# Mamba's products of u and B: two vector instructions of 512 columns become one of 1024, and its PSUM banks are renumbered

## The chip, the cores and the metric

The kernel runs on one core of a Trainium2 chip. The metric is the device time of one execution in microseconds (us). Three runs of the kernel before gave 3101.04, 3102.86 and 3115.13 us; their median is 3102.86 us. PE is the matrix engine, DVE the vector engine, ACT the scalar engine, POOL the GpSimd engine, SP the engine that here only issues DMAs. Each works through its own list of instructions in order and meets the others at semaphores.

## The reference, cut to what matters

Four batches of 1024 tokens with 128 channels go through a mixture-of-experts layer, a Mamba layer (forward and backward in time), the mixture again, a ternary layer, an attention layer and the ternary layer again. The change lies in the Mamba layer alone:

```python
def _selective_scan(x, dt, Bm, Cm, A, D):
    dA = jnp.exp(dt[..., None] * A)
    dBx = (dt * x)[..., None] * Bm[:, :, None, :]

    def step(h, inputs):
        dA_t, dBx_t, C_t = inputs
        h = dA_t * h + dBx_t
        y = jnp.einsum('bdn,bn->bd', h, C_t)
        return (h, y)
    ...
    return jnp.swapaxes(ys, 0, 1) + x * D[None, None, :]
```

Here x has 256 inner channels and the state has 16 entries for each channel. The inner channels lie on 128 partitions in two halves. The product dBx needs, for each of the 16 state entries, u = dt * x of both halves and one row of B, the same for every channel.

## The kernel before, in words

The Mamba layer is cut into 16 blocks of 512 tokens (b = 0 to 15): for each batch two chunks forward, then the same two chunks backward. `place(b)` gives batch, direction and chunk. In a block, v = 0 to 15 counts the state entries; Q = 16 b + v numbers the rows of B through the whole layer, and G = 2 Q + h the pairs of a row and a half h.

For each Q the engines do the following. PE copies row Q of B to all 128 partitions with one matrix product against a selecting matrix and leaves it in one of three PSUM banks, `Bp` (function `rows`, L1322). DVE multiplies u of a half with it (L1619): the product of half 0 goes to one of two other banks, `bx`, that of half 1 overwrites the row in its bank. DVE then runs the recurrence over the 512 tokens with one scan instruction for each half (function `scan`, L1596). ACT makes the decays dA for the scans three entries ahead (L1514). POOL multiplies each finished state with C (L1728), which SP has broadcast by DMA, and PE adds the results up in PSUM (function `add_y`, L1388). A block that is the second chunk of a direction carries on from the first one's last state; its scans name `a_H` among their inputs.

DVE takes product G before scan G-1, so that a scan never waits for the product just ahead of it: product, scan, product, scan, all through the layer. The one exception is the start of block 1, where scan 31 stands ahead of product 32.

The row of Q goes to a bank that row Q-3 has left, so PE holds it until scan 2Q-5 (the second half of Q-3) is done: the `wait(pe, s_scan, 2 * (Q - BRING) + 2)` of `rows`. On PE's list row v+2 stands at step v, ahead of the other work of that step (`o_use`: the projections x, z, xp, dt of later blocks) and ahead of `add_y(v - 1)`. A step with an x projection has twelve more matrix products (L1340 to L1342). The first `add_y` of a block opens the accumulation (L1378, and L1380 in the backward blocks) and, in blocks with b % 4 of 1 or 2, waits until ACT has copied the block before out of PSUM (`drain_y`, L1521).

The product u = dt * x for block b+1 is POOL's (L1741), the second half of it at v = 13 (14 in the blocks with b % 4 of 3) of block b. DVE waits for it ahead of the first product of each block.

Of the kernel before, what the change touches and what calls it, by code (L numbers as in the profile page):

```python
# [10 lines left out]
ALU = mybir.AluOpType  # L11
AX = mybir.AxisListType.X

P = 128
# [3 lines left out]
BLK = 512  # L18
# [5 lines left out]
def wait(eng, sem, value):  # L24

    if not isinstance(value, int) or value > 0:
        eng.wait_ge(sem, value)
# [18 lines left out]
class Phase:  # L46
# [5 lines left out]
    def sb(self, name, shape, dt=F32):  # L52
        return self.ctx.enter_context(self.nc.sbuf_tensor(f"{self.tag}_{name}", shape, dt))
# [4 lines left out]
    def sem(self, name):  # L58
        s = self.ctx.enter_context(self.nc.semaphore(f"{self.tag}_{name}"))
        self.sems.append(s)  # L60
        return s
# [1071 lines left out]
def mamba(nc, tag, x, ident, w, back):  # L1133

    NS = 16
    DBC = 2 * 2 * NS
    DBL = DBC + 8
    HALF = 2
# [4 lines left out]
    UB = NS * HALF  # L1143
    NB = 2 * NCH * NBATCH
# [3 lines left out]
    BRING = 3  # L1148
    LEAD = 3

    def place(b):

        return b // 4, (0, 0, 1, 1)[b % 4], (0, 1, 1, 0)[b % 4]

    def has_scan(b):
        return 0 <= b < NB
# [49 lines left out]
    with ExitStack() as ctx:  # L1206
        ph = Phase(nc, ctx, tag)
# [9 lines left out]
        sel = sb("sel", [P, NS, P], F32R)  # L1217
# [9 lines left out]
        bcs = sb("bcs", [P, 4, BLK], F32R)  # L1227
        dt, u = sb("dt", [P, 2, HALF, BLK]), sb("u", [P, 2, HALF, BLK])
# [10 lines left out]
        ring = sb("ring", [P, 4, 2 * BLK])  # L1239

        Y = ph.ps("Y", [P, HALF, BLK])
        bx = ph.ps("bx", [P, 2, BLK])
        Bp = ph.ps("Bp", [P, BRING, BLK])
        O = ph.ps("O", [P, BLK])

        crow = nc.dram_tensor(f"{tag}_crow", (4, NS, BLK), F32, kind="Internal").ap()
# [12 lines left out]
        s_dt, s_u = sem("dt"), sem("u")  # L1259
        s_rest = sem("rest")  # L1260
        s_B = sem("B")
        s_cb = [sem(f"cb{r}") for r in range(RING)]
        s_dA, s_bx, s_scan = sem("dA"), sem("bx"), sem("scan")
# [15 lines left out]
        def window(b, g):  # L1279

            _, d, _ = place(b)
            r = g // RING
            first = b % 2 == 0
            start = (ROUNDS - r if first else 0) if d == 0 else (r if first else ROUNDS)
            carry = BLK - 1 + ROUNDS - r if d == 0 else r
            return g % RING, slice(start, start + BLK), slice(carry, carry + 1)

        def chunk(c):
            return slice(c * BLK, (c + 1) * BLK)

# [3 lines left out]
        with nc.Block() as block:  # L1294
# [16 lines left out]
            def _(pe):  # L1311
                def rows(b, v):

                    Q = b * NS + v
                    if Q >= NB * NS:
                        return
                    if Q % NS == 0:
                        pe.wait_ge(s_bcs, Q // NS + 1)
                    wait(pe, s_scan, 2 * (Q - BRING) + 2)
                    if Q == 0:  # L1320
                        pe.wait_ge(s_rest, 2)
                    pe.matmul(Bp[:, Q % BRING, :], sel[:, Q % NS, :], bcs[:, Q // NS % 4, :], start=True, stop=True)\  # L1322
                      .then_inc(s_B, 1)

                def o_use(b, v, use):
# [65 lines left out]
                for b in range(-1, NB + 1):  # L1391
                    uses = uses_of(b)
                    if b == -1:
                        pe.wait_ge(s_pad, 4)
                    if b == 0:
                        pe.wait_ge(s_pre, 3)
                        rows(0, 0)
                        rows(0, 1)
                    for v in range(NS):
                        if (b, v) == (-1, 1):  # L1400
                            pe.wait_ge(s_wl, 2)
                        if (b, v) == (-1, 5):
                            pe.wait_ge(s_ld, 16 * len(LOADS))
                        if has_scan(b):
                            rows(b, v + 2)
                        if v in uses:
                            o_use(b, v, uses[v])
                        if has_scan(b) and v:
                            add_y(b, v - 1)
                    if has_scan(b):  # L1410
                        add_y(b, NS - 1)

            @block.scalar
            def _(act):
# [89 lines left out]
                def decay(b, v):  # L1504
# [6 lines left out]
                    for h in range(HALF):  # L1511
                        G = b * UB + 2 * v + h
                        wait(act, s_scan, G - ARING + 1)
                        act.activation(dA[:, G % ARING, :], dt[:, b % 2, h, :], ACT.Exp,  # L1514
                                       scale=aneg[:, d, h, v:v + 1]).then_inc(s_dA, 1)
# [38 lines left out]
            def _(dve):  # L1554
# [21 lines left out]
                        dve.tensor_tensor(ys[:, h, c, :], zs[:, h, c, :], Y[:, h, :], ALU.mult).then_inc(s_g, 1)  # L1576

                def product(G):
                    return bx[:, G // 2 % 2, :] if G % 2 == 0 else Bp[:, G // 2 % BRING, :]

                def scan(G):
                    b, g = G // UB, G % UB
                    _, d, _ = place(b)
                    dve.wait_ge(s_dA, G + 1)
                    dve.wait_ge(s_bx, G + 1)
                    wait(dve, s_hc, G - RING + 1)
                    s, span, carry = window(b, g)
                    if b % 2 == 0:
                        init = 0.0
                    else:  # L1590
                        dve.wait_ge(s_scan, G - UB + 1)
                        init = H[:, s, carry]
                    out, a, bb = H[:, s, span], dA[:, G % ARING, :], product(G)
                    if d == 1:
                        out, a, bb = out[:, ::-1], a[:, ::-1], bb[:, ::-1]
                    dve.tensor_tensor_scan(out, a, bb, init, ALU.mult, ALU.add).then_inc(s_scan, 1)  # L1596
# [11 lines left out]
                for b in range(-1, NB + 1):  # L1608
                    uses = uses_of(b)
                    for v in range(NS):  # L1610
                        if has_scan(b):
                            for h in range(HALF):
                                G = b * UB + 2 * v + h
                                dve.wait_ge(s_B, b * NS + v + 1)
                                if G == UB:
                                    scan(G - 1)
                                if G % UB == 0:
                                    dve.wait_ge(s_u, 2 * (b + 1))
                                dve.tensor_tensor(product(G), u[:, b % 2, h, :], Bp[:, G // 2 % BRING, :],  # L1619
                                                  ALU.mult).then_inc(s_bx, 1)  # L1620
                                if G not in (0, UB):
                                    scan(G - 1)
                            if G == NB * UB - 1:
                                scan(G)
                        if (b, v) in RETURNS:
                            n, group = RETURNS[b, v]
                            returned(n)
# [728 lines left out]
def macaron_program(nc, hidden, identity, out, moe, mam, tern, att):  # L2356

    PAD = 2 * TPB
    with ExitStack() as ctx:
# [33 lines left out]
        back = [Returned(nc, ctx, f"m{run}", run, rows["o"]) for run in range(2)]  # L2393
        moe_ffn(nc, "m0", x, ident, moe, rows, back[0], loads)
        mamba(nc, "a0", x, ident, mam, back[0])
        moe_ffn(nc, "m1", x, ident, moe, rows, back[1])
        ternary_ffn(nc, "t0", x, ident, tern, back=back[1])
# [130 lines left out]
```

## Time and profile before

| What | Value |
|---|---|
| Median of three runs | 3102.86 us |
| The profiled execution, its own time | 3107.43 us |
| The profiled execution, span from first to last instruction | 3105.7 us |
| Mean granted clock of PE over the span | 0.918 |
| Busy share of the span: PE, DVE, ACT, POOL | 83%, 74%, 57%, 45% |
| The Mamba layer's scans run | from about 400 to 1390 us |

The profile shows one execution. Of each instruction it has the start, the duration and the idle time of its engine ahead of it, with the engine whose signal ended that idle time. The span is 1.7 us shorter than the execution's own time. The busy shares are means over layers with different limits, so the stretch of the Mamba layer is read by itself.

### The profile page before, as it was taken

Reading aid. Unit: us, or ns where it says so; the run is one execution under the profiler, and the core shown is the slowest. Engines: PE = TensorE matmul, PEld = TensorE weight load, DVE = VectorE, ACT = ScalarE, POOL = GpSimd, SP = SyncE. Lnnn points to the kernel's source line nnn. Section 1 sums busy time; section 2 is a strip of 40 time slices with the busy share of each in tenths; the row PEclk is TensorE's granted clock in tenths of the full one; section 3 lists DMA queues with packets and bytes.
Section 4 is the critical chain, followed back from the end, with each engine's and each line's share of the span. In section 5 each row is a group of like instructions: output and inputs, shape, how many; then the busy total and the mean of one; then the engine's idle time right before and its main releaser. Section 6 shows DMA issues by size and latency. Waiting matters only on the chain. (4 is left out here: it accounts for less than half of the span.)

```text
span 3105.7 us, 38564 instructions
## 1 busy us (share of the span) xinstructions
PE 2563.3 (83%) x11128; PEld 1689.8 (54%) x11128; DVE 2301.7 (74%) x4037; ACT 1782.5 (57%) x3099; POOL 1412.9 (45%) x1518
## 2 busy tenths in 40 slices
PE   6888467878789889776888589969888889886999
PEld 5676333334334334225766468856555556554887
DVE  6687388999999999997678545467878777774444
ACT  3466465547556656523466445546777667765554
POOL 2466388888788888862466440021211211111000
PEclk7899778989999999996899789979999999998999
DMA  2146322222222222211246210020000000001000
GB/s 67 35 119 124 86 73 62 77 69 74 65 72 74 74 72 72 72 58 41 43 124 132 80 28 1 0 93 1 1 1 1 2 1 1 1 1 38 7 8 14
DMA packets 99805, 152.39 MB, mean 49 GB/s; under 512 B 12940, under 2 KB 50572, under 8 KB 99028
## 3 DMA queue, kind: packets, MB, share of 16 engines
q1 hardware_dynamic: 82052, 98.41, 10.6%
q0 software_dynamic: 17040, 51.07, 7.1%
q8 instruction: 91, 1.49, 0.2%
q14 instruction: 110, 0.90, 0.1%
q10 hardware_dynamic: 512, 0.53, 0.1%
HBM read 131.08 MB, written 18.87 MB: 48 GB/s over the span
## 5 line engine op out<-in xcount | busy, mean ns | idle before, releaser
L1728 POOL TENSOR_TENSOR a_hc<-a_H,a_cb 128x512 f32<-128x512 f32 x512 | 623.8, 1230 | 148.5 <-DVE a_H L1596 139.9
L1388 PE MATMUL a_Y<-a_hc,ident 128*128 128x512 f32 x1024 | 531.3, 631 | 51.6 <-POOL a_hc L1728 47.5
L2194 DVE TENSOR_REDUCE a_mx<-a_W 128x1 f32<-128x512 f32 (+3 forms) x768 | 397.1, 549 | 154.3 <-PE a_W L1983 102.7
L2094 ACT ACTIVATE a_pt<-a_W 128x512 f32<-128x512 f32 (+3 forms) x768 | 353.3, 492 | 225.3 <-PE a_W L1996 222.0
L1514 ACT ACTIVATE a_dA<-a_dt,a_aneg 128x512 f32<-128x512 f32 x512 | 340.4, 714 | 206.4 <-DVE a_H L1596 102.9
L1388 PEld LDWEIGHTS a_Y<-a_hc,ident 128*128 128x128 f32 x1024 | 186.7, 196 | 293.7 <-POOL a_hc L1728 182.9
L1996 PE MATMUL a_W<-a_Q,a_K 128*128 128x512 f32 (+3 forms) x768 | 303.0, 400 | 5.2 <-issue 3.0
L2335 POOL TENSOR_TENSOR a_spare<-a_zero 128x1 f32<-128x1 f32 x128 | 27.7, 216 | 580.0 <-ACT a_pt L2094 580.0
L1980 PE MATMUL a_W<-a_K,a_Q 128*128 128x512 f32 (+3 forms) x768 | 273.5, 363 | 20.5 <-DVE a_mx L2194 10.8
L1322 PE MATMUL a_Bp<-a_bcs,a_sel 128*128 128x512 f32 x256 | 177.4, 695 | 99.3 <-DVE a_H L1596 92.0
L432 ACT ACTIVATE m_raw<-m_U,m_wg 128x512 f32<-128x512 f32 x248 | 173.1, 699 | 144.2 <-PE m_U L327 129.3
L1041 DVE TENSOR_TENSOR t_hl<-t_raw,t_hh 128x512 fp32r<-128x512 f32 x128 | 87.4, 690 | 203.1 <-ACT t_hh L942 179.4
L597 DVE TENSOR_TENSOR m_hl<-m_raw,m_hh 128x512 fp32r<-128x512 f32 x248 | 171.7, 693 | 81.0 <-ACT m_hh L436 63.4
L1996 PEld LDWEIGHTS a_W<-a_Q,a_K 128*128 128x128 f32 x768 | 145.8, 192 | 142.3 <-issue 69.4
L703 POOL DMA_INDIRECT m_xg<-m_xrows,m_gidx x184 | 190.2, 1034 | 70.6 <-issue 54.9
L1619 DVE TENSOR_TENSOR a_bx<-a_u,a_Bp 128x512 f32<-128x512 f32 x256 | 172.6, 674 | 44.2 <-PE a_Bp L1322 25.9
L837 PE MATMUL t_U<-t_hh,t_wh 128*128 128x512 f32 x512 | 201.4, 393 | 0.0
L2012 PE MATMUL a_PV<-a_pt,a_V 128*32 128x512 f32 (+3 forms) x1536 | 166.3, 505 | 42.5 <-POOL a_pt L2338 41.5
L839 PE MATMUL t_U<-t_hl,t_wh 128*128 128x512 f32 x512 | 199.5, 390 | 0.0
L838 PE MATMUL t_U<-t_hh,t_wl 128*128 128x512 f32 x512 | 199.3, 389 | 0.0
L941 ACT ACTIVATE t_raw<-t_U,t_scal 128x512 f32<-128x512 f32 x128 | 88.3, 690 | 187.5 <-PE t_U L839 161.5
L1101 POOL TENSOR_TENSOR t_veps<-t_mv,t_eps 128x4 f32<-128x4 f32 x20 | 4.0, 200 | 381.9 <-DVE t_mv L80 381.7
(331 smaller groups left out, 6412.7 us busy)
## 6 DMA issues: line engine op xcount, KB each, us to landing
a_cb<-a_crow SPq DMA_DIRECT2D x256, 256.0 KB, 3.3
m_orows<-m_yt SPq DMA_DIRECT2D x46, 256.0 KB
a_Q<-attention_zeros POOLq DMA_DIRECT2D x3, 2048.0 KB, 13.5
t_wst<-ternary_w SPq DMA_DIRECT2D x22, 256.0 KB, 2.7
m_xrows<-m_pool SPq DMA_DIRECT2D x16, 256.0 KB, 2.3
m_xg<-m_xrows,m_gidx POOLq DMA_INDIRECT x184
out<-x SPq DMA_DIRECT2D x8, 256.0 KB, 2.3
m_wg<-moe_ws SPq DMA_DIRECT2D x2, 516.0 KB, 4.6
```

The source lines that it names most:

```text
L703: pool.indirect_dma_start(xg[:, j % NXG, t * P:(t + 1) * P], None, xrows, bass.IndirectOffsetOnAxis(ap=gidx[:, n:n + 1], axis=0))\
L837: pe.matmul(out, wh[:, piece, c], rhs_h, start=start, stop=False)
L838: pe.matmul(out, wl[:, piece, c], rhs_h, start=False, stop=False)
L839: return pe.matmul(out, wh[:, piece, c], rhs_l, start=False, stop=stop)
L1322: pe.matmul(Bp[:, Q % BRING, :], sel[:, Q % NS, :], bcs[:, Q // NS % 4, :], start=True, stop=True)\
L1388: pe.matmul(Y[:, h, :], ident[:], hc[:, g % HCRING, :], start=False, stop=v == NS - 1).then_inc(s_y, 1)
L1514: act.activation(dA[:, G % ARING, :], dt[:, b % 2, h, :], ACT.Exp, scale=aneg[:, d, h, v:v + 1]).then_inc(s_dA, 1)
L1728: pool.tensor_tensor(hc[:, G % HCRING, :], H[:, s, span], cb[:, v % RING, :], ALU.mult).then_inc(s_hc, 1)
L1980: mm = pe.matmul(out, Q[:, g * GH + j, tile(t)], K[:, g, c * BLK:c * BLK + cols], start=True, stop=not diag)
L1996: pe.matmul(W[:, 3 + u % 3, 0:BLK - r * P], K[:, g, tile(kt)], Q[:, g * GH + j, c * BLK + r * P:(c + 1) * BLK], start=True, stop=True).the ...
L2094: act.activation(pt[:, u % PR, 0:BLK - r * P], W[:, 3 + u % 3, 0:BLK - r * P], ACT.Exp).then_inc(s_exp, 1)
L2194: dve.tensor_reduce(dst, W[:, s % 3, 0:min(BLK, (t + 1) * P - c * BLK)], AX, ALU.max)\
```

## The change

The products of both halves are made by one instruction of 1024 columns. It reads u of both halves and the row of B twice, and writes half 0's product into one of the two banks for it and half 1's product over the row. The five banks that were two tensors become one, `BX`; the rows go to its banks 0, 4 and 1 in turn, half 0's products to 2 and 3. One access pattern with a positive or negative step reaches both banks of a Q.

The order on DVE changes with it: the product of Q now stands ahead of both scans of Q-1. The product waits for its row (`s_B`), for the scan that last read half 0's bank (`s_scan`), and at v = 0 for both halves of u. PE's third row of B waits for the first product.

```diff
         Y = ph.ps("Y", [P, HALF, BLK])
-        bx = ph.ps("bx", [P, 2, BLK])
-        Bp = ph.ps("Bp", [P, BRING, BLK])
+        BX = ph.ps("BX", [P, 2 + BRING, BLK])
...
+        def row_bank(Q):
+            return (0, 4, 1)[Q % BRING]
+
+        def half_bank(Q):
+            return 2 + Q % 2
+
+        def both_banks(Q):
+            first, second = half_bank(Q), row_bank(Q)
+            if second > first:
+                return BX[:, first:second + 1:second - first, :]
+            return BX[:, first:(second - 1 if second else None):second - first, :]
+
...
                     if Q == 0:
                         pe.wait_ge(s_rest, 2)
-                    pe.matmul(Bp[:, Q % BRING, :], sel[:, Q % NS, :], bcs[:, Q // NS % 4, :], start=True, stop=True)\
+                    if Q == 2:
+                        pe.wait_ge(s_bx, 2)
+                    pe.matmul(BX[:, row_bank(Q), :], sel[:, Q % NS, :], bcs[:, Q // NS % 4, :], start=True, stop=True)\
                       .then_inc(s_B, 1)
...
                 def product(G):
-                    return bx[:, G // 2 % 2, :] if G % 2 == 0 else Bp[:, G // 2 % BRING, :]
+                    return BX[:, row_bank(G // 2) if G % 2 else half_bank(G // 2), :]
...
-                            for h in range(HALF):
-                                G = b * UB + 2 * v + h
-                                dve.wait_ge(s_B, b * NS + v + 1)
-                                if G == UB:
-                                    scan(G - 1)
-                                if G % UB == 0:
-                                    dve.wait_ge(s_u, 2 * (b + 1))
-                                dve.tensor_tensor(product(G), u[:, b % 2, h, :], Bp[:, G // 2 % BRING, :],
-                                                  ALU.mult).then_inc(s_bx, 1)
-                                if G not in (0, UB):
-                                    scan(G - 1)
-                            if G == NB * UB - 1:
-                                scan(G)
+                            Q = b * NS + v
+                            if Q == NS:
+                                scan(2 * Q - 2)
+                                scan(2 * Q - 1)
+                            if v == 0:
+                                dve.wait_ge(s_u, 2 * (b + 1))
+                            dve.wait_ge(s_B, Q + 1)
+                            wait(dve, s_scan, 2 * Q - 3)
+                            dve.tensor_tensor(both_banks(Q), u[:, b % 2, :, :],
+                                              BX[:, row_bank(Q), :].unsqueeze(1).broadcast_to([P, HALF, BLK]),
+                                              ALU.mult).then_inc(s_bx, 2)
+                            if Q not in (0, NS):
+                                scan(2 * Q - 2)
+                                scan(2 * Q - 1)
+                            if Q == NB * NS - 1:
+                                scan(2 * Q)
+                                scan(2 * Q + 1)
```

In the order of instructions that follow, the scan is named SCALAR_TENSOR_TENSOR and the product TENSOR_TENSOR; the names in brackets are the semaphores that an instruction waits for (`a0_B`: the row of B, `a0_u`: u, `a0_scan`: earlier scans, `a0_bx`: products). This is DVE at the border from block 2 to block 3, before:

```order
L1596 SCALAR_TENSOR_TENSOR a_H<-a_dA,a_Bp 128x512 [waits a0_hc,a0_bx,a0_dA]
L1619 TENSOR_TENSOR a_Bp<-a_u,a_Bp 128x512 [waits a0_B]
L1596 SCALAR_TENSOR_TENSOR a_H<-a_dA,a_bx 128x512 [waits a0_hc,a0_bx,a0_dA]
L1619 TENSOR_TENSOR a_bx<-a_u,a_Bp 128x512 [waits a0_u,a0_B]
L1596 SCALAR_TENSOR_TENSOR a_H<-a_dA,a_Bp 128x512 [waits a0_hc,a0_bx,a0_dA]
L1619 TENSOR_TENSOR a_Bp<-a_u,a_Bp 128x512 [waits a0_B]
```

The same place after:

```order
L1633 TENSOR_TENSOR a_BX<-a_u,a_BX 128x2x512 [waits a0_scan,a0_B]
L1609 SCALAR_TENSOR_TENSOR a_H<-a_dA,a_BX 128x512 [waits a0_hc,a0_bx,a0_dA] x2
L1633 TENSOR_TENSOR a_BX<-a_u,a_BX 128x2x512 [waits a0_B,a0_scan,a0_u]
L1609 SCALAR_TENSOR_TENSOR a_H<-a_dA,a_BX 128x512 [waits a0_hc,a0_bx,a0_dA] x2
L1633 TENSOR_TENSOR a_BX<-a_u,a_BX 128x1024 [waits a0_scan,a0_B]
```

The product that waits for u and for a row of B stood ahead of one scan of the block before; it now stands ahead of two. The same holds for every other row of B inside a block.

This is DVE at the border from block 0 to block 1, before:

```order
L1619 TENSOR_TENSOR a_Bp<-a_u,a_Bp 128x512 [waits a0_B]
L1596 SCALAR_TENSOR_TENSOR a_H<-a_dA,a_bx 128x512 [waits a0_hc,a0_bx,a0_dA]
L1596 SCALAR_TENSOR_TENSOR a_H<-a_dA,a_Bp 128x512 [waits a0_bx,a0_hc,a0_dA,a0_B]
L1619 TENSOR_TENSOR a_bx<-a_u,a_Bp 128x512 [waits a0_u]
L1619 TENSOR_TENSOR a_Bp<-a_u,a_Bp 128x512 [waits a0_B]
```

And after:

```order
L1633 TENSOR_TENSOR a_BX<-a_u,a_BX 128x2x512 [waits a0_scan,a0_B]
L1609 SCALAR_TENSOR_TENSOR a_H<-a_dA,a_BX 128x512 [waits a0_hc,a0_bx,a0_dA] x4
L1633 TENSOR_TENSOR a_BX<-a_u,a_BX 128x2x512 [waits a0_B,a0_scan,a0_u]
L1633 TENSOR_TENSOR a_BX<-a_u,a_BX 128x2x512 [waits a0_scan,a0_B]
```

Here the last scan of block 0 no longer stands behind the wait for a row of B. PE's, ACT's and POOL's own orders stay as they were.

## Rows read from the trace of the kernel before

**Rows 1.** Busy time of each engine from 400 to 1390 us; instructions in brackets.

```profile
400.00:1390.00 990.00, 807.49 (x2038) 368.84 (x2036) 936.92 (x1114) 581.67 (x931) 833.27 (x701) 0.94 0.24 71
```

**Rows 2.** DVE by line, 400 to 1395 us: count, busy us, mean ns, idle before.

```profile
L1619 DVE TENSOR_TENSOR a_bx<-a_u,a_Bp 128x512 f32<-128x512 f32 x256 | 172.6, 674 | 44.2 <-PE a_Bp L1322 25.9 <-POOL a_u L1741 18.0
L1619 DVE TENSOR_TENSOR a_Bp<-a_u,a_Bp 128x512 f32<-128x512 f32 x256 | 171.9, 672 | 0.0
```

**Rows 3.** DVE's timeline at block 15's end: start, duration, instruction.

```profile
1382.24 0.67 DVE L1619 TENSOR_TENSOR a_Bp<-a_u,a_Bp 128x512 f32<-128x512 f32 x1
1382.82 1.27 DVE L1596 TENSOR_TENSOR_SCAN a_H<-a_dA,a_H,a_bx 128x512 f32<-128x512 f32 x1
1384.01 0.67 DVE L1619 TENSOR_TENSOR a_bx<-a_u,a_Bp 128x512 f32<-128x512 f32 x1
...
1386.36 1.26 DVE L1596 TENSOR_TENSOR_SCAN a_H<-a_dA,a_H,a_bx 128x512 f32<-128x512 f32 x1
1387.55 1.25 DVE L1596 TENSOR_TENSOR_SCAN a_H<-a_dA,a_H,a_Bp 128x512 f32<-128x512 f32 x1
```

**Rows 4.** DVE by line, 353 to 362 us: the same operation, other widths.

```profile
L1600 DVE TENSOR_TENSOR a_hc<-a_hc,a_wi 128x256 f32<-128x256 f32 x8 | 2.8, 418 | 11.7 <-DMA a_hc<-mamba_conv_rows 11.7
L1604 DVE TENSOR_TENSOR a_wcl<-a_hc,a_wch 128x2048 fp32r<-128x2048 f32 x1 | 2.3, 2284 | 0.0
```

**Rows 5.** DVE's waits, 400 to 1392 us: us in total, times, longest.

```profile
DVE a_bx L1619 <- PE a_Bp L1322: 25.9, 10, 5.0
DVE a_bx L1619 <- POOL a_u L1741: 18.0, 6, 6.0
```

**Rows 6.** Timeline, block 15, a row that nothing delays.

```profile
1354.06 0.50 PE L1322 MATMUL a_Bp<-a_bcs,a_sel 128*128 128x512 f32 x1 [1.06 <-DVE a_H L1596]
...
1359.23 0.67 DVE L1619 TENSOR_TENSOR a_bx<-a_u,a_Bp 128x512 f32<-128x512 f32 x1
```

**Rows 7.** Timeline, block 14, the fifth row (v = 4).

```profile
1281.38 1.88 PE L1378 MATMUL a_Y<-a_xs,a_diag 128*128 128x512 f32 x2 [3.32 <-ACT a_ys L1521]
...
1284.25 1.21 DVE L1596 TENSOR_TENSOR_SCAN a_H<-a_dA,a_bx 128x512 f32<-128x512 f32 x1
...
1287.93 0.79 PE L1322 MATMUL a_Bp<-a_bcs,a_sel 128*128 128x512 f32 x1
1288.76 0.70 DVE L1619 TENSOR_TENSOR a_bx<-a_u,a_Bp 128x512 f32<-128x512 f32 x1 [3.31 <-PE a_Bp L1322]
```

**Rows 8.** Timeline, block 9, the fifth row.

```profile
991.87 0.79 PE L1322 MATMUL a_Bp<-a_bcs,a_sel 128*128 128x512 f32 x1
...
993.20 0.67 DVE L1619 TENSOR_TENSOR a_bx<-a_u,a_Bp 128x512 f32<-128x512 f32 x1
```

**Rows 9.** Timeline, block 8, the fifth row.

```profile
935.40 0.79 PE L1322 MATMUL a_Bp<-a_bcs,a_sel 128*128 128x512 f32 x1
...
937.51 0.67 DVE L1619 TENSOR_TENSOR a_bx<-a_u,a_Bp 128x512 f32<-128x512 f32 x1
```

**Rows 10.** Timeline, u for block 8, and block 8's first product.

```profile
921.20 1.25 POOL L1741 TENSOR_TENSOR a_u<-a_dt,a_xs 128x512 f32<-128x512 f32 x1
...
922.56 0.70 DVE L1619 TENSOR_TENSOR a_bx<-a_u,a_Bp 128x512 f32<-128x512 f32 x1 [1.98 <-POOL a_u L1741]
```

**Rows 11.** Timeline, u for block 14, and block 14's first product.

```profile
1269.37 1.26 POOL L1741 TENSOR_TENSOR a_u<-a_dt,a_xs 128x512 f32<-128x512 f32 x1
...
1271.65 0.67 DVE L1619 TENSOR_TENSOR a_bx<-a_u,a_Bp 128x512 f32<-128x512 f32 x1
```

**Rows 12.** Busy time by stretch, start of blocks 8 and 12; granted clock third from right.

```profile
926.00:940.00 14.00, 12.91 (x41) 7.58 (x42) 14.00 (x19) 8.00 (x13) 9.03 (x8) 1.00 0.27 76
1160.00:1174.00 14.00, 12.98 (x29) 7.23 (x28) 11.44 (x15) 6.66 (x11) 7.89 (x7) 0.68 0.23 76
```

**Rows 13.** Timeline, block 12, the fifth row.

```profile
1172.62 0.79 PE L1322 MATMUL a_Bp<-a_bcs,a_sel 128*128 128x512 f32 x1
1173.45 0.69 DVE L1619 TENSOR_TENSOR a_bx<-a_u,a_Bp 128x512 f32<-128x512 f32 x1 [2.56 <-PE a_Bp L1322]
```

## Prediction

> **What bounds the kernel now.** I read the busy times by stretch first, since the change touches the Mamba layer alone. From 400 to 1390 us DVE is busy 936.9 of 990 us [rows 1]; PE has 807, POOL 833, ACT 582. DVE sets the pace, and what lies on it counts in full unless DVE would have waited anyway.
>
> Then the lines of DVE: 256 products that go to the other banks and 256 in place, 674 and 672 ns each, and 44.2 us of idle time ahead of the first kind [rows 2]. The view of waits says what that idle time is: ten waits for a row of B from PE, 25.9 us, and six for u from POOL, 18.0 us [rows 5]. So two things must be worked out: what the wider instruction saves, and what the new order does to these waits.
>
> **What the wider product saves.** The durations of neighbours overlap, so I take distances of starts. At the end of block 15 nothing waits [rows 3]: from a product to the next scan 0.58 us, from a scan to the next product 1.19, and from one scan straight to the next 1.19 too. Scans that follow each other therefore cost nothing extra. Two products take 2 x 0.585 = 1.17 us of DVE's time, a row of B with its two scans 1.17 + 2.38 = 3.55.
>
> No 1024-column product stands in the trace. The same operation takes 418 ns with 256 columns and 2284 ns with 2048 [rows 4], that is 1866 ns for 1792 columns, 1.04 ns each; 512 more columns are 0.533 us. The wide product's distance is then 0.585 + 0.533 = 1.12 us, and a row of B saves 0.05 us, 256 of them 13.3 us. Bounds: if only the columns counted (1.07 us) 0.10 for each, 26 us; if it cost two products 0; and if two whole durations (1.34 us instead of 1.17) came to light, it would lose 0.17 each, 45 us. I take 13.3, because 256, 512 and 2048 columns lie on one line and nothing in that operation changes but its length. The bank step adds nothing that I can see: the in-place product already reads and writes one bank at 672 ns, the other reads one and writes another at 674 [rows 2].
>
> **What the order takes away.** Product Q now stands ahead of both scans of Q-1. PE may only write row Q once scan 2Q-5 is over. Before, three products and three scans lay between that scan and the product that needs the row: an undelayed row starts on PE at 1354.06, and the product starts at 1359.23, 5.17 us later [rows 6]. After, one wide product and two scans lie between, 1.12 + 2.38 = 3.50, less the overlap 3.4. The cover shrinks by one scan (1.19) and one product (0.58), 1.77 us, besides the saving counted above. An undelayed row had 5.17 - 0.50 = 4.67 to spare and keeps 2.9. It is the delayed rows that count.
>
> Where DVE already waits, the wait grows by that 1.77. At the moment the late row lands, DVE has one scan more ahead of it than before, 1.19; and the scan that set off PE's chain came 0.58 later, since both halves' products now precede it. Where a row arrives with less than 1.77 to spare, a new wait of the difference appears. In a block the fifth row (v = 4) is the tightest: PE has opened the accumulation and done the first x projection in front of it. Rows that are late in the same unbroken run of PE's work add nothing more. By the fifth rows of the 16 blocks:
>
> Eight blocks (1, 2, 4, 6, 10, 11, 12, 14) have nothing to spare. In block 14 PE ends the row at 1288.72 and the product starts at 1288.76, after 3.31 us of waiting [rows 7]; block 12 reads alike [rows 13]. I take 1.73 each, 13.8 us. Three (5, 9, 13) have 0.54 to 0.57: in block 9 the row ends at 992.66 and the product starts at 993.20 [rows 8]; 1.2 each, 3.6. Four (3, 7, 8, 15) have 1.31: in block 8 936.19 and 937.51 [rows 9]; 0.45 each, 1.8. Block 0's first x projection hangs on a subtraction on DVE that itself now comes one scan earlier, so only later rows there lose, 0.4. Together 19.6 us. Of the ten waits [rows 5] one lies in block 0, two each in 2 and 6, one each in 4, 10, 11, 12 and 14.
>
> The wait for u loses the same scan. POOL's chain to u ends a long run of work that a scan set off, so 1.19 + 0.58 again. In block 8 u ends at 922.45 and the product starts at 922.56 after 1.98 of waiting [rows 10]. Four blocks like it (3, 4, 8, 12) give 7.1; block 2, where a decay held a scan just before, 1.5; block 1 nothing, since its scan 31 no longer waits for a row. That is 8.6. Three blocks have 1.0 to spare, as block 14 [rows 11] (1270.63 to 1271.65), two 1.15 to 1.17; the small waits there lie in front of the same late fifth row, which POOL's same run sets, and I count them at nothing; they would be 3.6 at most.
>
> What queues behind a waiting product are its two neighbours' scans, and POOL, ACT's decays and PE's next rows wait for those; that is why the whole layer shifts. The decays are made three entries ahead, over 10 us, and hide it. The third row of B, which now waits for the first product, delays one transposition at the layer's start; its reader on DVE stands behind three products and four scans, so nothing shows.
>
> **The sum.** Inside a stretch that ends in a wait the 0.05 saved is lost again. A block's first quarter ends in the late row and its last quarter often in the late u; I keep half of 13.3, 6.7 us. So 19.6 + 8.6 - 6.7 = 21.5 us longer. The profiled execution took 3107.4, which gives 3128.9. It lies 4.6 above the median of the runs, 3102.9; against that I expect 3124.
>
> The Trainium skill, Trace Analysis, Optimizing Scalar/DVE Operations, says that an instruction of DVE has a fixed cost of access, about 125 ns on PSUM, and that larger operations help an engine that is saturated. DVE is that here [rows 1], but the distances show 0.585 - 0.533 = 0.052 us beyond the columns [rows 3, 4], less than half; by the page's figure the saving would be an estimated 32 us in place of 13.3. [...]
>
> **Rivals.**
> A, the other side: the covers are enough. The mechanism is PE's time ahead of the fifth row. If PE reaches it about 1.8 us earlier relative to the scans than in this trace, no wait grows and the 13.3 us are kept: 3102.9 - 13 = 3090. The undelayed rows with 2.9 left speak for it; eight blocks with nothing left speak against it. It ends level where the waits grow by 13.3 / 16 = 0.83 us a block. Chance 0.13.
> B, the saving is larger: all of 672 - 533 = 139 ns goes with the second product, 35.6 us, half of it kept, 17.8. Then 3102.9 + 28.2 - 17.8 = 3113. The starts 0.58 apart [rows 3] speak against it. Chance 0.12. It is what the Trainium skill says in Trace Analysis, Optimizing Scalar/DVE Operations (above).
> C, the clock: DVE's longer waits leave PE idle at more block borders, and its granted clock falls there. Blocks 8 and 12 do the same work; at block 8's start the clock is 1.00, that is 2.4 GHz, at block 12's the mean is 0.68, part of it at 1.2 GHz [rows 12]. There the fifth row is late by 2.56 where block 8 had 1.32 to spare [rows 9, 13], 3.9 us. If four more blocks go the same way, 15.5 us more: 3140. Chance 0.13.
> D, the wide product costs two whole durations: 45 us lost instead of 6.7 won, 3176. Chance 0.03.
>
> **How the numbers follow.** My forecast has 0.59, with its own range 3112 to 3137. A measurement of this kernel tells about 0.5%, 15.5 us, from no change: the borders are 3087.3 and 3118.4. Slower takes most of the forecast, C, D and a part of B, 0.65; the same takes nearly all of A, most of B and the forecast's low end, 0.29; faster is the end of A with a saving near its upper bound, 0.06. The range is 3094 to 3141.
>
> **What would show it.** The product of 1024 columns lasts about 1.21 us and the next scan starts 1.12 after it; scan follows scan at 1.19. DVE's busy time from 400 us on falls by some 13 us, its waits for rows of B grow from 25.9 to about 45 us, those for u from 18 to about 25, each wait at a fifth row longer by some 1.7 us. An undelayed row has 2.9 us to spare. I am wrong if the waits stay near 44 us, if the wide product's distance is not between 1.07 and 1.17, or if PE's clock at the block borders differs from before.

## The result, and the profile after

In paired runs the changed kernel took 3124.65 us in the median and the kernel before 3112.34. The ratio is 1.005, with a 95% interval from 1.0036 to 1.0064, so the change costs 11 to 20 us, some 15.6. (The medians differ by 12.3 us, the means by 15.6.) The kernel before was itself 9.5 us slower in these runs than in the three shown at first (3102.86). The forecast of 3124 us is therefore to be judged by its difference: 21.5 us longer was forecast, 15.6 was measured. That 3124 and 3124.65 lie so close is luck.

The profiled execution of the changed kernel took 3121.6 us, its span is 3119.8 us and its mean granted clock 0.923. First the stretch that [rows 1] shows of before, and three shorter ones at the start of blocks 8 and 12 (busy us of PE, PE's weight loads, DVE, ACT and POOL; then the granted clock, the DMA share and GB/s):

```profile
400.00:1390.00 990.00, 802.26 (x1998) 360.69 (x1999) 904.48 (x847) 588.04 (x935) 819.34 (x693) 0.94 0.24 70
...
940.00:944.00 4.00, 3.72 (x6) 1.67 (x7) 3.79 (x5) 0.72 (x1) 3.08 (x4) 0.63 0.17 55
...
948.00:952.50 4.50, 4.50 (x16) 2.50 (x15) 3.63 (x4) 2.80 (x5) 3.66 (x4) 1.00 0.24 54
...
1180.00:1194.00 14.00, 12.78 (x34) 6.76 (x34) 11.52 (x12) 7.89 (x13) 7.24 (x6) 0.88 0.30 72
```

DVE is busy 904.5 of these 990 us, where it had 936.9. It does less work per us, and yet the layer takes longer. DVE by line (as in [rows 2]):

```profile
L1609 DVE TENSOR_TENSOR_SCAN a_H<-a_dA,a_H,a_BX 128x512 f32<-128x512 f32 x256 | 312.3, 1261 | 0.0
L1633 DVE TENSOR_TENSOR a_BX<-a_u,a_BX 128x1024 f32<-128x1024 f32 x256 | 309.4, 1209 | 81.0 <-PE a_BX L1335 40.1 <-POOL a_u L1758 24.2 <-issue 16.1
```

The 256 wide products last 1209 ns each, and 81.0 us of idle time stand ahead of them, against 44.2 before. DVE's waits (as in [rows 5]: us in total, times, longest) split it:

```profile
DVE a_BX L1633 <- PE a_BX L1335: 40.1, 15, 4.9
DVE a_BX L1633 <- POOL a_u L1758: 24.2, 8, 10.9
DVE a_BX L1633 <- issue: 16.1, 3, 8.1
```

The third line is waits for which the view names no releaser. They are the first products of blocks 4, 8 and 12, each some 0.1 us behind the end of POOL's u, so they are counted as waits for u: 40.3 us in all, against 18.0. The end of block 15, where nothing waits (as in [rows 3]):

```profile
1396.25 1.20 DVE L1633 TENSOR_TENSOR a_BX<-a_u,a_BX 128x1024 f32<-128x1024 f32 x1
1397.37 2.44 DVE L1609 TENSOR_TENSOR_SCAN a_H<-a_dA,a_H,a_BX 128x512 f32<-128x512 f32 x2
1399.73 1.20 DVE L1633 TENSOR_TENSOR a_BX<-a_u,a_BX 128x1024 f32<-128x1024 f32 x1
```

From product to scan 1.12 us, from one product to the next 3.48. Two halves and their scans took 3.55 by the prediction's reading of [rows 3].

To set the kernels side by side I cut each trace at the first product's start and the last scan's end, and split that stretch into DVE's waits (idle times of more than 0.06 us) and the rest. "Before" and "after" are the kernels without and with the change; e1 to e11 are the experiments below, all but e2 edits of after:

| Kernel | Ratio (95%) | Layer us | Waits | Rest |
|---|---|---|---|---|
| before | 1 | 987.5 | 51.8 | 935.7 |
| after | 1.0050 (1.0036 to 1.0064) | 1002.1 | 82.9 | 919.2 |
| e1 order alone | 1.0079 (1.0052 to 1.0106) | 1015.4 | 79.5 | 935.9 |
| e2 banks alone | 1.0000 (0.9985 to 1.0015) | 988.7 | 52.9 | 935.7 |
| e3 product between scans | 0.9973 (0.9956 to 0.9991) | 980.9 | 61.8 | 919.0 |
| e4 product behind scans | 1.0008 (0.9991 to 1.0026) | 989.3 | 51.9 | 937.3 |
| e5 copy out earlier | 0.9978 (0.9963 to 0.9993) | 982.6 | 63.7 | 918.9 |
| e6 x projection split | 1.0034 (1.0018 to 1.0050) | 998.9 | 78.6 | 920.2 |
| e7 = e3 + e5 | 0.9923 (0.9896 to 0.9951) | 964.3 | 45.6 | 918.8 |
| e8 = e3 + e5 + e6 | 0.9914 (0.9887 to 0.9942) | 963.0 | 44.1 | 918.8 |
| e9 gate later | 1.0107 (1.0083 to 1.0131) | 1022.3 | 102.6 | 919.8 |
| e10 u earlier | 1.0005 (0.9988 to 1.0022) | 988.8 | 68.3 | 920.5 |
| e11 = e3 + e5 + e10 | 0.9924 (0.9908 to 0.9940) | 956.1 | 34.0 | 922.1 |

The ratios are to the kernel before on the same chip. The layer is read from one execution each, but it mostly moves with the ratio: 14.5 us longer after, where the ratio says 15.6. (It doesn't in e11, 31.4 us shorter than before where the ratio says 23.7.) The waits gain 31.1 us, the rest loses 16.6. What lies outside the layer is work that the change doesn't touch: after, the layer began 5.8 us later and what follows it took 6.2 us less.

### The profile page after: what moved, and what is told of

The parts are those of the page before. It is cut to its first block and busy times, and to the rows that moved or that the text cites. A ratio compares the mean times of both kernels' runs of the same rounds, so it can differ in the third digit from the quotient of the medians.

```text
span 3119.8 us, 38563 instructions
## 1 busy us (share of the span) xinstructions
PE 2577.9 (83%) x11128; PEld 1691.9 (54%) x11128; DVE 2284.9 (73%) x3781; ACT 1786.5 (57%) x3099; POOL 1409.2 (45%) x1518
## 5 line engine op out<-in xcount | busy, mean ns | idle before, releaser
L1401 PE MATMUL a_Y<-a_hc,ident 128*128 128x512 f32 x1024 | 539.3, 638 | 65.3 <-POOL a_hc L1745 57.8
L1633 DVE TENSOR_TENSOR a_BX<-a_u,a_BX 128x1024 f32<-128x1024 f32 x256 | 309.4, 1209 | 81.0 <-PE a_BX L1335 40.1
L1609 DVE TENSOR_TENSOR_SCAN a_H<-a_dA,a_H,a_BX 128x512 f32<-128x512 f32 x256 | 312.3, 1261 | 0.0
L1609 DVE TENSOR_TENSOR_SCAN a_H<-a_dA,a_BX 128x512 f32<-128x512 f32 x256 | 297.0, 1200 | 0.5 <-POOL a_hc L1745 0.5
L1335 PE MATMUL a_BX<-a_bcs,a_sel 128*128 128x512 f32 x256 | 175.1, 685 | 98.0 <-DVE a_H L1609 85.4
```

The source lines that it names most:

```text
L1401: pe.matmul(Y[:, h, :], ident[:], hc[:, g % HCRING, :], start=False, stop=v == NS - 1).then_inc(s_y, 1)
L1633: dve.tensor_tensor(both_banks(Q), u[:, b % 2, :, :], BX[:, row_bank(Q), :].unsqueeze(1).broadcast_to([P, HALF, BLK]), ALU.mult).then_inc( ...
```

## The experiments

**e1: the order without the wide instruction.** Two products of 512 columns stand where the wide one stands.

```diff
-  dve.tensor_tensor(both_banks(Q), u[:, b % 2, :, :],
-                    BX[:, row_bank(Q), :].unsqueeze(1).broadcast_to([P, HALF, BLK]),
-                    ALU.mult).then_inc(s_bx, 2)
+  for h in range(HALF):
+      dve.tensor_tensor(product(2 * Q + h), u[:, b % 2, h, :], BX[:, row_bank(Q), :],
+                        ALU.mult).then_inc(s_bx, 1)
```

> The order and the banks of the changed kernel, but each half's product an instruction of its own of 512 columns, both ahead of both scans. Theory (the order): DVE's waits for rows of B and for u stay as in the changed kernel, about 80 us, because product Q still needs its row a scan and a product earlier; the 0.06 us a row are not saved, so the kernel is some 25 to 31 us slower than before, ratio 1.008 to 1.010. Rival (the wide instruction itself, by holding two PSUM banks at a time, makes PE late): the waits fall back to about 52 us and the ratio is 1.000.

Measured 1.0079. DVE's waits of this kernel:

```profile
DVE a_BX L1634 <- PE a_BX L1335: 40.7, 15, 5.7
DVE a_BX L1634 <- POOL a_u L1758: 37.5, 11, 10.8
```

They are nearly those of after, 40.7 and 37.5 against 40.1 and 40.3, and the rest is that of before (935.9 to 935.7). The order alone makes the waits: 79.5 us in all, 27.7 more than before. The wide instruction wins back 16.7 us of the rest, and 3.4 of them are lost again to longer waits (82.9 after). It makes none of the loss. In the ratios the two kernels differ by 0.0029, 9 us, with intervals that overlap.

Here are block 8's first product, which waits for u, and block 9's fifth:

```profile
937.09 1.29 DVE L1634 TENSOR_TENSOR a_BX<-a_u,a_BX 128x512 f32<-128x512 f32 x2 [3.75 <-POOL a_u L1758]
...
1010.70 0.69 DVE L1634 TENSOR_TENSOR a_BX<-a_u,a_BX 128x512 f32<-128x512 f32 x1 [1.27 <-PE a_BX L1335]
```

The first waited 1.98 before [rows 10], so the order adds 1.77; after it waits 4.00. The second had 0.54 to spare [rows 8]; after it waits 1.54.

**e2: the banks without the order.** The loop of before, with its two products, in the five banks of `BX`.

```diff
-  dve.tensor_tensor(product(G), u[:, b % 2, h, :], Bp[:, G // 2 % BRING, :],
+  dve.tensor_tensor(product(G), u[:, b % 2, h, :], BX[:, row_bank(G // 2), :],
```

> The five banks in the changed kernel's order (rows in 0, 4, 1, half 0's products in 2 and 3), with the instructions and their order as before. Theory (the order): no difference, ratio 1.000, waits about 52 us. Rival (the banks): 1.005.

Measured 1.0000; its waits read as those of [rows 5]:

```profile
DVE a_BX L1632 <- PE a_BX L1335: 28.3, 12, 5.7
DVE a_BX L1632 <- POOL a_u L1754: 16.7, 5, 6.0
```

The numbering of the banks and the wait of the third row cost nothing that can be measured. As it does the work of before in the order of before, e2 also shows how far a wait differs between two executions: those for u by 0.12 us at most, the fifth rows of blocks 3, 5, 6, 7, 9, 11 and 13 by no more than 0.01, but block 2's by 2.60 us, block 12's by -2.56, and those of 4, 14 and 15 by 0.9 to 1.5.

**e3: the wide product between the two scans.** One scan of Q-1 stands ahead of product Q, the other behind it. The cover from scan 2Q-5 to the product has three scans again, and no product stands next to a scan that reads it.

```diff
+  if Q not in (0, NS):
+      scan(2 * Q - 2)
   if v == 0:
       dve.wait_ge(s_u, 2 * (b + 1))
...
   if Q not in (0, NS):
-      scan(2 * Q - 2)
       scan(2 * Q - 1)
```

> The wide product stands between the two scans of the row before, one scan later than in the changed kernel. Theory (the order): from the scan that frees a bank to the product that needs the row there are now three scans and one wide product, 3 x 1.18 + 1.12 = 4.65 us against 3.4 in the changed kernel and 5.2 before. Each of the 15 or so waits is about 0.6 us longer than before in place of 1.8; busy time still falls by 16 us, of which about half is lost in stretches that end in a wait. Sum: 3 to 8 us faster than before, ratio 0.997 to 0.999. Rival (the wide instruction costs something wherever it stands): 1.003 to 1.005, as the changed kernel.

Measured 0.9973, 24 us below after. The rest stays at 919.0, the waits fall from 82.9 to 61.8:

```profile
DVE a_BX L1635 <- issue: 43.2, 15, 6.9
DVE a_BX L1635 <- POOL a_u L1759: 11.9, 2, 10.9
```

Here the view names no releaser for most of them. By the ends of the rows and of u: block 8's u is waited for 2.74 us instead of 4.00, block 9's fifth row 0.25 instead of 1.54, block 8's has 0.53 us to spare. One scan more in the cover, 1.18 us, takes about one scan off a late row and a late u. In block 14 the fifth row is later still (5.40): its delay does not come from the cover, which e5 takes up.

**e4: the wide product behind both scans.** The full cover, but each product now stands directly ahead of the scan that needs it. Half 0's bank may then be used again at once; the rows lie in banks 0, 2 and 4.

```diff
+  if Q not in (0, NS):
+      scan(2 * Q - 2)
+      scan(2 * Q - 1)
...
-  wait(dve, s_scan, 2 * Q - 3)
+  wait(dve, s_scan, 2 * Q - 1)
```

> The wide product stands behind both scans of the row before (banks: rows in 0, 2, 4, half 0's products in 1, 1, 3). Theory (the order): from the scan that frees a bank to the product there are two wide products and four scans, 2.23 + 4.72 = 6.9 us, more than before, so DVE's waits for rows and u fall to some 15 to 25 us. In exchange each scan follows at once on the product that it needs and has to wait for its end: 1.21 and a signal in place of 1.12, 0.1 to 0.2 us a row, 26 to 50 us. Ratio 0.993 to 1.004. Rival (waits come from the wide product or the banks): the waits stay at 80 us and the ratio is 1.013 or more.

Measured 1.0008. The waits of more than 0.2 us shrink to some 31, of which these are the most:

```profile
DVE a_BX L1636 <- PE a_BX L1335: 13.3, 6, 4.6
DVE a_BX L1636 <- POOL a_u L1758: 13.2, 2, 9.3
```

But the timeline of block 15 shows a new loss at every row:

```profile
1369.44 1.21 DVE L1636 TENSOR_TENSOR a_BX<-a_u,a_BX 128x1024 f32<-128x1024 f32 x1
1370.74 2.45 DVE L1609 TENSOR_TENSOR_SCAN a_H<-a_dA,a_H,a_BX 128x512 f32<-128x512 f32 x2
1373.11 1.21 DVE L1636 TENSOR_TENSOR a_BX<-a_u,a_BX 128x1024 f32<-128x1024 f32 x1
```

From product to scan 1.30 us instead of 1.12, from product to product 3.67 instead of 3.48. A scan that needs the product just ahead of it, and waits for its semaphore, starts only after that one's end. That would be 256 times 0.18, 46 us; by the layer it is some 39 (989.3 less 31.1 of waits, against 919.2 after). It eats what the cover gives. In the table half of it counts as waits, idle times of some 0.1 us at each scan. Both properties are wanted, and e3 has both.

**e5: block b-1 copied out of PSUM earlier.** Of after, one step of ACT alone is moved: in blocks with b % 4 = 2 the copy that the accumulation's opening waits for stands ahead of that step's other work.

```diff
+  if v == 1 and b > 0 and (b - 1) % 4 == 1:
+      drain_y(b - 1)
   if v - 1 in uses:
       o_read(b, v - 1, uses[v - 1])
   if has_scan(b):
       decay(b, v + LEAD)
-  if v == 1 and b > 0 and (b - 1) % 4 in (0, 1):
+  if v == 1 and b > 0 and (b - 1) % 4 == 0:
       drain_y(b - 1)
```

> The changed kernel, and in the blocks with b % 4 of 2 ACT copies the block before out of PSUM ahead of its reads of dt and the decays of that step, not behind them. Theory: the fifth row of blocks 2, 6, 10 and 14 (4.6 to 4.9 us late in the changed kernel) is late because PE can't open the accumulation before that copy; it comes some 2.5 to 3.5 us earlier, four times, 10 to 14 us in all: ratio to before 1.001 to 1.002. Rival (these rows are late by PE's work alone): no difference from the changed kernel, 1.005.

Measured 0.9978, below the 1.001 to 1.002 that I had looked for, the layer 19.5 us shorter than after. The waits for rows:

```profile
DVE a_BX L1635 <- PE a_BX L1335: 20.5, 11, 5.6
```

They fall from 40.1 to 20.5 us. The fifth rows of blocks 2, 6, 10 and 14 are no longer waited for at all; they had cost 4.94, 4.91, 4.61 and 4.62. PE opening the accumulation of block 14, first after, then in this kernel (compare [rows 7]):

```profile
1302.29 1.55 PE L1391 MATMUL a_Y<-a_xs,a_diag 128*128 128x512 f32 x2 [3.32 <-ACT a_ys L1534]
...
1265.63 1.13 PE L1391 MATMUL a_Y<-a_xs,a_diag 128*128 128x512 f32 x2
...
1269.17 1.88 PE L1401 MATMUL a_Y<-a_hc,ident 128*128 128x512 f32 x4
1270.49 0.79 PE L1335 MATMUL a_BX<-a_bcs,a_sel 128*128 128x512 f32 x1
...
1271.85 1.21 DVE L1635 TENSOR_TENSOR a_BX<-a_u,a_BX 128x1024 f32<-128x1024 f32 x1
```

The row ends at 1271.28 and the product starts at 1271.85, with 0.57 to spare. PE does not stand idle 3.32 us here. And the opening behind the idle time is quicker: 3.7 us, with a granted clock of 1.00, where after takes 5.4 with 0.68 (1302.3 to 1307.7 us), part of it at 1.2 GHz. I had looked for a gain of 10 to 14 us: the wait was counted, the slower opening behind it was not.

**e6: the x projection split.** In blocks with b % 4 of 0 or 1 half of the x projection's twelve matrix products moves behind the next row of B.

```diff
   elif kind == "x":
+      if b > 0 and b % 4 < 2:
+          x_taps(e, c, part, range(2))
+          later.append((e, c, part))
+          return
+      mm = x_taps(e, c, part, range(TAPS))
...
   rows(b, v + 2)
+  if later:
+      x_taps(*later.pop(), range(2, TAPS)).then_inc(s_O, 1)
```

> The changed kernel, and in blocks with b % 4 of 0 or 1 (from block 1 on) PE does six of the twelve products of an x projection ahead of the next row of B and six behind it. Theory: the fifth row of blocks 1, 4, 5, 8, 9, 12 and 13 is late (1.3 to 2.6 us in the changed kernel) because of those products; it comes 1.4 us earlier, so DVE's waits for rows fall from 40 to some 31 us and the ratio to before to 1.002. Rival (these rows wait for POOL's or ACT's results, not for PE's work): 1.005.

Measured 1.0034, where I had looked for 1.002 and some 31 us of waits for rows. The layer is 3.2 us shorter than after, but the intervals of the two ratios overlap, so a gain in the timed runs is not shown:

```profile
DVE a_BX L1645 <- PE a_BX L1335: 35.8, 14, 6.3
```

In blocks 4, 8 and 12 the fifth row's waits go from 1.28, 1.76 and 1.79 to 0, 0.09 and 0.70. In blocks 5, 9 and 13 each falls by only 0.65. There the opening waits for ACT's copy (0.48 us in block 5), which the x projection had hidden; taking PE's work away lets that wait show.

**e7 and e8: the parts together.** e7 is e3 and e5, e8 has e6 as well.

> The wide product between the two scans of the row before, and ACT's copy first in the blocks with b % 4 of 2. Theory: the two gains lie in different waits and add: 0.997 less 10 to 14 us, ratio 0.993 to 0.994. Rival (the copy's gain is given back at the next wait of the block): 0.997.

> The same with the x projection split as well. Theory: with the product between the scans the fifth rows of blocks 5, 9 and 13 are only 0.25 us late and that of block 1 0.55, so the split has about 1 us left to win: ratio within 0.001 of the kernel without it. Rival (PE's x projection holds up more than these rows): 0.990 or less.

Measured 0.9923 and 0.9914, both faster than the kernel before. e7's waits:

```profile
DVE a_BX L1637 <- issue: 21.9, 12, 6.9
DVE a_BX L1637 <- POOL a_u L1761: 12.0, 2, 10.9
DVE a_BX L1637 <- PE a_BX L1335: 3.8, 1, 3.8
```

Of after's layer e3 alone takes 21.2 us and e5 alone 19.5, together 37.8: the two gains add up nearly in full, so they are two causes. e6 adds nothing that these intervals tell apart.

**e9: the gate one row later.** The fifth rows of blocks 3, 7, 11 and 15 were not late in after. The theory: the opening there waits for DVE's own gate of the block before (two products from PSUM, L1589), and the new order had moved that gate forward by a scan with everything else. So the gate is put one row later.

```diff
-  if v == 1 and b > 0 and (b - 1) % 4 in (2, 3):
+  if v == 2 and b > 0 and (b - 1) % 4 in (2, 3):
       gate(b - 1)
```

> The changed kernel, with DVE's gate of the block before (the products with z, L1589) behind the third product and its scans, not behind the second's. Theory: the fifth row of blocks 3, 7, 11 and 15 kept 1.18 us to spare because PE's opening of the accumulation there waits for this gate, and the gate on DVE came a scan earlier with the change, which cancels what the product lost; one row later (3.4 us) the fifth row is late by some 2.2 us in these four blocks, 9 us, and by up to 2 us more in blocks 4, 8 and 12. Ratio to before 1.008 to 1.010. Rival (the fifth row there hangs on the last scan of the block before, as the prediction had it): the gate can move without effect, 1.005.

Measured 1.0107. The waits for u stay at 24.2 and 16.1 us, those for rows go from 40.1 to 61.3:

```profile
DVE a_BX L1633 <- PE a_BX L1335: 61.3, 23, 5.4
```

The fifth rows of blocks 3, 7, 11 and 15, with no wait in after, now wait 4.00, 4.57, 4.00 and 5.16 us. The gate does set them. The opening in block 15, first after, then here:

```profile
1358.14 1.12 PE L1391 MATMUL a_Y<-a_xs,a_diag 128*128 128x512 f32 x2 [0.68 <-DVE a_ys L1589]
...
1366.73 2.07 PE L1391 MATMUL a_Y<-a_xs,a_diag 128*128 128x512 f32 x2 [4.16 <-DVE a_ys L1589]
```

The loss is larger than the 2.2 us that I had worked out for each, and the ratio is above the 1.008 to 1.010, though its interval reaches down into them. As in e5 the opening behind the idle time is slower too: 6.4 us with a granted clock of 0.54, where after takes 3.5 with 1.00.

**e10: u earlier on POOL.** POOL makes u ahead of that step's two products with C.

```diff
+  if b >= 0 and slot_of(b, 6, "dt")(v):
...
+      pool.tensor_tensor(u[:, tb % 2, part, :], dt[:, tb % 2, part, :], xs[:, tb % 4, part, :],
+                         ALU.mult).then_inc(s_u, 1)
   if has_scan(b):
       for h in range(HALF):
...
-  if slot_of(b, 6, "dt")(v):
...
-      pool.tensor_tensor(u[:, tb % 2, part, :], dt[:, tb % 2, part, :], xs[:, tb % 4, part, :],
-                         ALU.mult).then_inc(s_u, 1)
```

> The changed kernel, with POOL's product u ahead of the two multiplications by C of the same step. Theory: DVE's waits for u (about 40 us, eleven of them, in the changed kernel) come from POOL's place for it; u comes 2.5 us earlier, the waits of about 1 us at blocks 6, 7, 10, 11 and 14 go, those at 3, 4, 8 and 12 shrink by 2.5 each: 15 us less waiting, of which the fifth rows of blocks 6, 10 and 14 take back 2 to 4. Ratio to before 1.000 to 1.002. Rival (u is late because of dt and the work before it, not because of its place): 1.005.

Measured 1.0005, the layer 13.3 us shorter than after:

```profile
DVE a_BX L1633 <- PE a_BX L1335: 47.5, 22, 6.0
...
DVE a_BX L1633 <- issue: 9.0, 3, 5.7
DVE a_BX L1633 <- POOL a_u L1741: 8.2, 2, 6.0
```

The waits for u fall from 40.3 to 17.2 us, but those for rows rise by 7.4: where DVE comes earlier to a block, the rows behind it are later relative to it.

**e11: e3, e5 and e10 together.**

> All three: the wide product between the scans, ACT's copy first in blocks with b % 4 of 2, u first on POOL. Theory: DVE's waits for u at blocks 1, 3, 4, 8 and 12 lose 2 to 2.5 us each, 10 us in all, on top of 0.992: ratio to before 0.988 to 0.990. Rival (what u gains is lost again at the fifth row): 0.992.

Measured 0.9924, above the 0.988 to 0.990 that I had looked for. Its layer is the shortest of all, 956.1 us, with the waits at 34.0:

```profile
DVE a_BX L1637 <- issue: 12.0, 12, 4.4
DVE a_BX L1637 <- POOL a_u L1744: 6.0, 1, 6.0
```

Against e7 its layer is 8.2 us shorter in the profiled executions, 0.0026 of the whole, and the ratios are the same. The intervals of the two (0.9896 to 0.9951 and 0.9908 to 0.9940) are too wide for 8 us, so whether the gain is real in the timed runs stays open. The rival, that the fifth rows lose it again, does not show in the trace: they wait less than in e7 (5.7 us against 8.2).

## Why the prediction came out as it did

**The mechanism** was the one forecast: the order takes one scan and one product from the time that hides PE's and POOL's chains, and what the wide product saves doesn't pay for it. e1 shows the order alone as the cause, e3 gives most of it back with the wide product kept. An undelayed row ends 2.84 us before its product (2.9 forecast), where it had 4.67. Of the signs that the prediction named, the waits for rows came out at 40.1 (about 45), but those for u at 40.3 (about 25). Of these, 7.2 us stood ahead of scans before, 4.8 for a row of B at block 1's start and 2.4 for a decay at block 2's; the rest were undersized, as told below.

**The saving was undersized.** The duration (1209 ns) and the distance (1.12) are as worked out, but the two scans take 2.36 together and not 2.38, and a row of B saves 16.6 / 256 = 0.065 us, not 0.052. e1 against after gives the same, 16.7 us. The Trainium skill, Perfetto Trace Analysis, Optimizing Scalar/DVE Operations, gives about 125 ns of fixed access cost for an instruction of DVE on PSUM; by it the saving would be an estimated 32 us. The runs have half. Rivals B and D fall with this step.

**Half of the saving lost again: more than the traces show, but within their spread.** The prediction took 13.3 and kept 6.7. e1, which has the order without the saving, tells the two apart: the order adds 27.7 us of waits (28.2 forecast), and of the 16.7 that the wide product saves 3.4 are lost again and 13.3 kept. That gives 27.7 - 13.3 = 14.4, against 21.5. The way in which it is lost is the one forecast. Each wait for u in blocks 3, 4, 8 and 12 grows by 1.76 or 1.77 in e1 (1.77 forecast) and by 2.02 to 2.05 after; the fifth rows of 5, 9 and 13 wait some 1.28 in e1 and 1.54 after. That is some 0.27 for each, what four rows of B save. At 0.27 the eleven waits for u and eleven late fifth rows would lose some 6 us. That it came out as 3.4 lies in the fifth rows of the other blocks, which differ by more than that between two executions (e2). So how much is lost again stays open; the 9 us between the timed runs of after and e1, with intervals that overlap, don't settle it either.

**The fifth rows, one by one, were less well told than their sum.** Added waits by block, forecast and measured:

| Blocks | Forecast each | Measured |
|---|---|---|
| 1, 2, 10, 14 | 1.73 | 2.55, 1.83, 1.31, 1.31 |
| 4, 6, 11, 12 | 1.73 | 0.38, 0.10, -0.34, -0.77 |
| 5, 9, 13 | 1.2 | 1.54, 1.54, 1.54 |
| 3, 7, 15 | 0.45 | 0, 0, 0 |
| 8 | 0.45 | 1.76 |

Together 12.8 against 19.2 forecast. The measured values of blocks 2, 4, 12, 14 and 15 are no finer than the 0.9 to 2.6 us by which e2 differs from before there; those of 3, 5, 7, 9, 11 and 13 are. The timeline of after at the fifth rows of blocks 8, 9, 14 and 15, with block 8's u at the head:

```profile
935.12 1.26 POOL L1758 TENSOR_TENSOR a_u<-a_dt,a_xs 128x512 f32<-128x512 f32 x1
936.46 1.23 DVE L1633 TENSOR_TENSOR a_BX<-a_u,a_BX 128x1024 f32<-128x1024 f32 x1 [4.00 <-issue]
...
940.28 3.30 PE L1401 MATMUL a_Y<-a_hc,ident 128*128 128x512 f32 x4 [2.72 <-POOL a_hc L1745]
...
953.38 1.23 DVE L1633 TENSOR_TENSOR a_BX<-a_u,a_BX 128x1024 f32<-128x1024 f32 x1 [1.76 <-PE a_BX L1335]
...
1008.77 0.79 PE L1335 MATMUL a_BX<-a_bcs,a_sel 128*128 128x512 f32 x1
1009.65 1.23 DVE L1633 TENSOR_TENSOR a_BX<-a_u,a_BX 128x1024 f32<-128x1024 f32 x1 [1.54 <-PE a_BX L1335]
...
1309.73 1.23 DVE L1633 TENSOR_TENSOR a_BX<-a_u,a_BX 128x1024 f32<-128x1024 f32 x1 [4.62 <-PE a_BX L1335]
...
1363.00 0.80 PE L1335 MATMUL a_BX<-a_bcs,a_sel 128*128 128x512 f32 x1
...
1364.98 1.20 DVE L1633 TENSOR_TENSOR a_BX<-a_u,a_BX 128x1024 f32<-128x1024 f32 x1
```

Block 9, with 0.54 to spare before, waits 1.54 now, a shift of 2.1 [rows 8]; in e1 it is 1.8. Block 14 waits 4.62 for 3.31 [rows 7]. Block 15 keeps 1.19 of its 1.31 to spare: its row is behind DVE's own gate, which came forward together with the product. The prediction treated blocks 3, 7, 11 and 15 as if their delay were PE's alone, and e9 shows that it isn't.

Block 8 is the reverse. Its row had 1.31 to spare and is 1.76 late, 3.07 in place of 1.77. The product at the block's start came 4.00 us late because of u, PE waited 2.72 for POOL's work behind it, and its granted clock from 940 to 944 us is 0.63, part of it at 1.2 GHz, where block 8's start had 1.00 from 926 us on [rows 12]. That is rival C in one block. In block 12 the opposite happened: 0.88 from 1180 to 1194 us against 0.68 before, and its fifth row's wait fell from 2.56 to 1.79 [rows 13]. Over the layer the clock is 0.94 in both, so C's 15.5 us did not come. But a changed clock at the block borders was one of the prediction's signs of being wrong, and in these two blocks it came. e7 shows the two blocks side by side, from the first product to the fifth:

```profile
902.40:920.40 18.00, 14.35 (x30) 7.75 (x31) 14.83 (x14) 7.49 (x13) 10.64 (x9) 0.72 0.25 71
1132.90:1147.60 14.70, 11.76 (x32) 5.88 (x32) 14.70 (x15) 7.96 (x13) 9.48 (x8) 0.95 0.23 67
```

Both waited 2.79 us for u, and block 8's fifth row is 3.02 us late with a clock of 0.72, block 12's 0.52 early with 0.95. That the lower clock caused block 8's extra 1.3 us after is an inference from these rows; no run held the clock fixed.

**The waits for u were undersized.** Added: 2.05, 2.05, 2.02 and 2.02 in blocks 3, 4, 8 and 12 (1.77 forecast), 1.37 in block 2 (1.5), 0.95 in block 1 (nothing), and 1.11, 1.09, 1.11, 0.91 and 0.93 in blocks 6, 10, 14, 7 and 11. These last five had 1.0 to 1.17 to spare [rows 11], and the prediction counted them at nothing because the fifth row behind would absorb them. It did not: they are 5.2 us together, and in e1 3.6, the prediction's own bound. Together u costs 15.6 instead of 8.6; by e1 the order is 12.5 of it and the saving that is lost again some 3. This excess and the fifth rows' shortfall cancel, which is why the sum of both, 28.4 against 28.2 forecast, fits so well. That is luck. The additions in blocks 1 and 2 count two waits of scans before:

```profile
DVE a_H L1596 <- PE a_Bp L1322: 4.8, 1, 4.8
DVE a_H L1596 <- ACT a_dA L1514: 2.4, 1, 2.4
```

**The rivals.** A, enough cover, falls: the waits grew by 31.1. What it names is right as a lever, since e3 gives a scan of cover back, e5 makes rows earlier, and both are faster than before. e1 has the product broken up into two instructions in the same order and is no faster. What makes the waits is the order, not the length of the instruction.

## What to carry to other kernels

When two instructions are joined, whatever stood between them moves to one side; work out for each chain that it starts or ends how many instructions of the pacing engine still cover it, and choose the place of the joined instruction by that (here between the two scans: 24 us better than ahead of both). Keep one independent instruction between a producer and its reader on the same engine, as e3 does and e4 doesn't. Where a late engine has stood idle, look at its clock behind the idle time too: in block 14 and in e9 the slower opening took 1.7 and 2.9 us on top of the wait. When a row is late, find which engine's release holds it (here ACT's copy, DVE's gate, PE's projection, POOL's u, each in other blocks), since each needs another cure and each hides the next.

## What the runs showed that I had not expected

- A scan right behind the product whose result it reads starts 1.30 us after it instead of 1.12 (e4), 0.18 us more than with another instruction between them. It waits for the product's semaphore, and e4 doesn't tell what part of the 0.18 is the semaphore's.
- Traces differ in stages that no edit touched: what follows the layer took from 1708.3 us (e7) to 1729.7 (e3), on different chips, and from 1720.1 (e1) to 1729.7 on one. A stretch compared between the same two instructions tells more than the span.
- Moving one copy of ACT a few instructions forward (e5) gained more than the wide product saves: 19.5 us of the layer against 16.6.
